# Prefix heads interleaved with the first pass's heads, transposes and routing steps placed ahead of the query product, one score product a tile

### Which function is being tuned?

```python
x = x + attention(layernorm(x))          # x: 4 x 4096 x 2048
x = x + mixture_of_experts(layernorm(x))
# attention, 16 heads of 128, weights Wq, Wk, Wv, Wo of 2048 x 2048
q = silu(x @ Wq.T);  f = sigmoid(x @ Wk.T);  log_f = log_sigmoid(f);  v = x @ Wv.T
k = 1.0 - exp(log_f)
A = cumsum(log_f)                        # inside a chunk of 64 tokens
def step(S, chunk):
    q_dec, k_dec = qc * exp(Ac), kc * exp(-Ac)
    scores = where(tril, q_dec @ k_dec.T, 0.0)
    o = scores @ vc + q_dec @ S
    k_rem = kc * exp(A_last - Ac)
    return exp(A_last) * S + k_rem.T @ vc, o
y = rmsnorm(o) @ Wo.T
# mixture: softmax gate over 8 experts, the best 2 of them, and one shared expert;
# each is (silu(x @ w1.T) * (x @ w3.T)) @ w2.T with 1024 inner columns
```

### What was edited?

- Steps alternate: prefix head 0, own head 0 of the first pass, prefix head 1, and so on for 32 steps; both steps of a pair use one load of `wk`, and each pair of heads one load of `wv`. The prefix has its own transposed input `xpT` and value buffers `vp`; all seven input tiles are normalized and transposed ahead of the loop or at its start.
- Layer-norm transposes of the next pass (`pe_ln`) and the routing steps (`pe_left`) stand ahead of the query product of the next head on TensorE, on ScalarE ahead of the state scaling, and on VectorE the routing steps stand ahead of the state update.
- The scores of a 128-token tile are one product of 128 x 128 in place of two. The unused quarter could overflow, so the scan starts each chunk with 2^-32, and the mask, `G` and a new copy `Gs` carry the factors 2^64 back.
- SyncE clears `xs` in groups of five stores spread over the 32 steps. GpSimd issues weight loads two heads ahead for a pair.

```diff
+SMALL = 2.0 ** -32
+BACK = 2.0 ** 64
...
+QH = [(g % 2, g // 2) for g in range(32)] + [(g // 16, g % 16) for g in range(32, NG)]
...
+for _g, (_q, _h) in enumerate(QH):
+    _u = None
+    if _q == 0 and _h % 2 == 1 and _h < 15:
+        _u = (0, _h // 2 + 1)
+    elif _q and _h % 2 == 0 and _h < 14:
+        _u = (_q, _h // 2 + 1)
+    elif 0 < _q < 4 and _h == 14:
+        _u = (_q + 1, 0)
+    if _u:
+        VAT[_g] = _u
+        VU.append(_u)
+VN = {u: i for i, u in enumerate(VU)}
...
+    return g // 2 if g < 32 else g - 16
...
+    return j if q < 2 else (q - 1) * 8 + j
...
+        self.xp = [at("xp%d" % i, [128, D], BF16, 32768 + 4096 * i) for i in range(7)]
+        self.xpT = at("xpT", [128, 16, PRE], BF16, 98304)
+        self.vp = [at("vp%d" % i, [128, 3, 256], BF16, 110592 + 1536 * i) for i in range(2)]
...
+        self.Gs = at("Gs", [128, 2, 4], F32, o + 5216)
...
+        q, i = QH[g][0], w_index(g)
         w = 384 if q == 0 else 512
-        t.wait_ge(self.d_wk[g % 2], 16 * (g // 2 + 1))
+        t.wait_ge(self.d_wk[i % 2], 16 * (i // 2 + 1))
         t.wait_ge(self.a_ln, 2 * (ln_index(q, 3 if q else 2) + 1))
...
-                           self.xT[q % 2][:, k, 0:w], start=(k == 0), stop=(k == 15))
+            ins = t.matmul(self.ps[:, b, 0:w], self.wk[i % 2][:, k * 128:(k + 1) * 128],
...
-                        t.wait_ge(self.d_wv[k // 8], 16 * (J + 1))
+                        t.wait_ge(self.d_wv[k // 8], 16 * (v_index(q, j) + 1))
...
+                                   self.x_of(q)[:, k, i * 128:(i + 1) * 128],
...
             self.pe_ln(t, 0, i, self.xp[i])
-        self.pe_v(t, 0)
+        self.pe_v(t, 0, 0)
         self.pe_k(t, 0)
-        for g in range(NG):
-            q, h = g // 16, g % 16
-            J = g // 2
+        for i in range(4):
+            self.pe_ln(t, 1, i, self.xp[3 + i])
+        self.pe_v(t, 1, 0)
+        for g, (q, h) in enumerate(QH):
             nt = 4 if q else 3
-            vt = self.v[J % 2]
+            vt = self.v_of(q, h // 2)
             vc = (h % 2) * 128
+            nextq = g + 1 < NG and QH[g + 1][0] > 0
             if g + 1 < NG:
                 self.pe_k(t, g + 1)
-            if g > 16:
+            if g and QH[g - 1][0]:
                 self.pe_ss(t, g - 1)
             t.wait_ge(self.v_kd, g + 1)
...
                 t.wait_ge(self.v_qt, own(g))
-                if g > 16:
-                    t.wait_ge(self.v_mask, own(g - 1))
+                if own(g) > 1:
+                    t.wait_ge(self.v_mask, own(g) - 1)
                 for i in range(4):
                     c = i * 128
-                    t.matmul(ps[0:64, 3, c:c + 64], self.kd[:, c:c + 64],
-                             self.qt[g % 2][:, c:c + 64], start=True, stop=True)
-                    ins = t.matmul(ps[:, 3, c + 64:c + 128], self.kd[:, c:c + 128],
-                                   self.qt[g % 2][:, c + 64:c + 128], start=True, stop=True)
+                    ins = t.matmul(ps[:, 3, c:c + 128], self.kd[:, c:c + 128],
+                                   qt[:, c:c + 128], start=True, stop=True)
                 ins.then_inc(self.t_sc, 1)
-            if 16 <= g + 1 < NG:
+            if h in (2, 5, 8, 11) and 0 < q < 4:
+                self.pe_ln(t, q + 1, h // 3, self.xb)
+            if q >= 2 and 1 <= h <= 3:
+                self.pe_left(t, q - 1, h, self.take)
+            if nextq:
                 self.pe_q(t, g + 1, 0)
             t.wait_ge(self.a_kT, g + 1)
-            t.wait_ge(self.a_v, 2 * J + 2)
+            t.wait_ge(self.a_v, 2 * VN[q, h // 2] + 2)
             if g:
-                t.wait_ge(self.v_T, t_count(g - 1, (4 if g > 16 else 3) - 1))
+                t.wait_ge(self.v_T, TC[g])
             for i in range(nt):
                 ins = t.matmul(ps[:, 5, i * 128:(i + 1) * 128], self.kT[:, i * 128:(i + 1) * 128],
                                vt[:, i, vc:vc + 128], start=True, stop=True)
             ins.then_inc(self.t_u, 1)
-            if 16 <= g + 1 < NG:
+            if nextq:
                 self.pe_q(t, g + 1, 1)
-            if h % 2 == 0 and J + 1 < 40:
-                self.pe_v(t, J + 1)
-            if h in (2, 5, 8, 11) and q < 4:
-                self.pe_ln(t, q + 1, h // 3, self.xb)
+            if g in VAT:
+                self.pe_v(t, VAT[g][0], VAT[g][1])
             if h == 0 and q >= 2:
                 self.pe_wo_block(t, q - 1)
             if q:
                 t.wait_ge(self.v_mask, own(g))
                 t.wait_ge(self.a_sp, 4 * own(g))
...
                     ins = t.matmul(ps[:, 6, c:c + 128], self.Sp[:, c:c + 128],
-                                   self.qt[g % 2][:, c:c + 128], start=False, stop=True)
+                                   qt[:, c:c + 128], start=False, stop=True)
                 ins.then_inc(self.t_o, 1)
-            if q >= 2 and 1 <= h <= 3:
-                self.pe_left(t, q - 1, h, self.take)
...
+        nt = 4 if q else 3
+
+        if q == 0 and j >= 2:
+            a.wait_ge(self.t_u, 2 * (2 * j - 3) + 1)
+        elif q and v_index(q, j) >= 2:
+            a.wait_ge(self.t_o, 2 * v_index(q, j) - 2)
...
+            self.act_ln(a, 1, i)
+        self.act_v(a, 1, 0)
+        for g, (q, h) in enumerate(QH):
             nt = 4 if q else 3
-            if g > 16:
...
+            if h in (2, 5, 8, 11) and 0 < q < 4:
+                self.act_ln(a, q + 1, h // 3)
+            if q >= 2 and 1 <= h <= 3:
+                self.act_left(a, q - 1, h)
             if q:
-                a.wait_ge(self.v_G, g + 1)
-                a.wait_ge(self.v_T, t_count(g - 16, (3 if g < 32 else 4) - 1))
...
                     a.mul(self.Sp[:, i * 128:(i + 1) * 128], src,
-                          self.G[:, g % 2, i:i + 1]).then_inc(self.a_sp, 1)
-            if 16 <= g + 1 < NG:
+                          self.Gs[:, g % 2, i:i + 1]).then_inc(self.a_sp, 1)
+            if g + 1 < NG and QH[g + 1][0]:
...
+            if g in VAT:
...
-            if h in (2, 5, 8, 11) and q < 4:
-                self.act_ln(a, q + 1, h // 3)
...
-            if q >= 2 and 1 <= h <= 3:
-                self.act_left(a, q - 1, h)
...
+        v.scalar_tensor_tensor(Gt[:, 0:1], self.ql[:, q % 2, h:h + 1], BACK, first[:, 0:1], OP.mult, OP.mult)
+        v.scalar_tensor_tensor(Gt[:, 1:nt], end[:, 0:nt - 1], BACK, first[:, 1:nt], OP.mult, OP.mult)
         v.tensor_copy(self.ql[:, (q + 1) % 2, h:h + 1], end[:, nt - 1:nt]).then_inc(self.v_G, 1)
+        v.wait_ge(self.v_G, g + 1)
+        v.tensor_scalar(self.Gs[:, g % 2, 0:nt], Gt[:, 0:nt], BACK, None, OP.mult)
         if g:
             v.wait_ge(self.t_kT, g)
-        if g > 16:
+        if g and own(g - 1):
...
         v.memset(self.AB[:, :], 0.0).then_inc(self.v_cst, 1)
         v.wait_ge(self.v_cst, 1)
-        v.memset(self.part(self.rst, 0, [[65, 16]]), 1.0)
-        v.memset(self.mask[0:64, 64:128], 1.0)
...
         self.dve_gates(v, 0)
         self.dve_chain(v, 0)
...
+            if q >= 2 and 1 <= h <= 3:
+                self.dve_left(v, q - 1, h)
...
                 self.dve_chain(v, g + 1)
...
+            if h in (1, 4, 7, 10) and 0 < q < 4:
...
             if h == 0 and q >= 2:
...
         self.dve_ffn(v)
...
-    def pool_wk(self, p, g):
-        if g >= 2:
-            p.wait_ge(self.t_k, g - 1)
-        p.dma_start(self.wk[g % 2][:, :], self.wk_t[g % 16, :, :]).then_inc(self.d_wk[g % 2], 16)
-
-    def pool_wq(self, p, g):
-        if g >= 18:
-            p.wait_ge(self.t_q, own(g - 2))
-        p.dma_start(self.wq[g % 2][:, :], self.wq_t[g % 16, :, :]).then_inc(self.d_wq[g % 2], 16)
-
-    def pool_wv(self, p, J):
-        if J:
-            p.wait_ge(self.t_v, 2 * J)
+    def pool_wk(self, p, i):
+
+        if i >= 2:
+            p.wait_ge(self.t_k, 2 * (i - 2) + 2 if i - 2 < 16 else i - 2 + 17)
+        p.dma_start(self.wk[i % 2][:, :], self.wk_t[i % 16, :, :]).then_inc(self.d_wk[i % 2], 16)
+
+    def pool_wq(self, p, i):
+        if i >= 2:
+            p.wait_ge(self.t_q, i - 1)
+        p.dma_start(self.wq[i % 2][:, :], self.wq_t[i % 16, :, :]).then_inc(self.d_wq[i % 2], 16)
+
+    def pool_wv(self, p, i, n):
+
+        if i:
+            p.wait_ge(self.t_v, 2 * (n + 1))
         for hf in range(2):
             p.dma_start(self.wv[:, 2048 * hf:2048 * (hf + 1)],
-                        self.wv_t[J % 8, :, 2048 * hf:2048 * (hf + 1)]).then_inc(self.d_wv[hf], 16)
+                        self.wv_t[i % 8, :, 2048 * hf:2048 * (hf + 1)]).then_inc(self.d_wv[hf], 16)
...
...
-        self.pool_wv(p, 0)
+        self.pool_wv(p, 0, 0)
         self.pool_wk(p, 0)
+        for i in range(4):
+            p.dma_start(self.xp[3 + i][:, :], self.x_own[i * 128:(i + 1) * 128, :]).then_inc(self.d_xp[3 + i], 16)
+        self.pool_wq(p, 0)
         self.pool_wk(p, 1)
-        self.pool_wv(p, 1)
-        self.pool_wk(p, 2)
-        self.pool_xb(p, 1, 0)
-        for g in range(NG):
-            q, h = g // 16, g % 16
-            if g + 3 < NG:
```

(147 more changed lines are left out.)

50 lines of the change are left out of this document (25 added, 25 removed).

### What does the profiler show before the change?

How to read it: one execution, slowest core, us unless ns; L and a number is a source line. 1 busy time by engine, 2 the same in 40 slices (tenths; PEclk the granted TensorE clock), 3 DMA queues, 4 the chain that set the end, 5 groups by cost and what they waited for, 6 DMA issues and landing times.

```text
span 2697.3 us, 44412 instructions; the slowest of 8 cores (2684.6 to 2697.3 us)
## 1 busy us (share of the span) xinstructions
PE 2440.7 (90%) x16048; PEld 1453.4 (54%) x16048; DVE 1055.4 (39%) x2094; ACT 713.3 (26%) x1354; POOL 341.5 (13%) x571
## 2 busy tenths in 40 slices
PE   4678677988899899989988999999999999999976
PEld 3455444545564555545644447666675676665432
DVE  4555334565654655555553131211211111111356
ACT  2434333234541554234422101111111112111000
POOL 1111011011110211011111101101111011011220
PEclk9889888999999999999989999999999999999988
DMA  6779999667764876568689779697797897989987
GB/s 125 133 133 203 217 221 160 137 188 141 135 116 141 184 123 116 126 169 154 109 166 250 192 213 171 144 177 161 148 186 161 154 179 154 187 164 230 225 290 263
DMA packets 114876, 461.77 MB, mean 171 GB/s; under 512 B 12880, under 2 KB 12896, under 8 KB 104416
## 3 DMA queue, kind: packets, MB, share of 16 engines
q0 software_dynamic: 81248, 295.25, 62.3%
q1 hardware_dynamic: 33408, 163.59, 17.5%
HBM read 611.39 MB, written 109.05 MB: 267 GB/s over the span
## 4 chain that ended last, share of the span: by engine, by line
PE 71%; DMA 13%; DVE 9%; issue 4%; ACT 2%; DVEq 0%; SPq 0%; POOL 0%; ACTq 0%; POOLq 0%
PE ps L573 25%; PE ps L600 13%; PE ps L378 10%; PE ps L386 8%; PE ps L352 5%; DMA wv<-wv_t 5%; PE ps L363 4%; DVE FW L882 3%; DMA out<-acc 3%; DMA out<-y 2%; PE ps L538 1%; DVE Tt L918 1%; DMA xb<-x_own 1%; PE ps L484 1%; DMA gg<-eo,idx 1%
## 5 line engine op out<-in xcount | busy, mean ns | idle before, releaser
L573 PE MATMUL ps<-xg,wr 128*128 128x320 bf16 x4096 | 557.7, 299 | 0.0
L573 PEld LDWEIGHTS ps<-xg,wr 128*128 128x128 bf16 x4096 | 400.8, 98 | 156.9
L352 PE MATMUL ps<-xT,wk 128*128 128x512 bf16 (+1 forms) x1280 | 296.2, 388 | 39.4 <-DVE qt L930 36.3
L378 PE MATMUL ps<-wv,xT 128*128 128x256 bf16 x2432 | 297.5, 287 | 23.2 <-DMA wv<-wv_t 21.2
L378 PEld LDWEIGHTS ps<-wv,xT 128*128 128x128 bf16 x2432 | 248.6, 103 | 73.0 <-issue 26.8
L600 PE MATMUL ps<-wr,gb 128*128 128x512 bf16 x1280 | 277.6, 379 | 1.0 <-DVE gb L1138 1.0
L830 ACT ACTIVATE sil<-ps 128x320 bf16<-128x320 f32 (+1 forms) x160 | 75.0, 469 | 706.3 <-PE ps L573 643.0
L1138 DVE TENSOR_TENSOR gb<-sil,ps 128x320 bf16<-128x320 bf16 x128 | 62.4, 488 | 492.3 <-PE ps L573 492.3
L1281 POOL DMA_DIRECT2D wr<-w_t x240 | 127.4, 544 | 965.4 <-PE ps L573 564.4
L363 PE MATMUL ps<-xT,wq 128*128 128x512 bf16 x1024 | 242.0, 379 | 0.0
L386 PE MATMUL ps<-wo,ob 128*128 128x512 bf16 x1024 | 227.3, 381 | 0.5
(11 more groups left out here) (143 smaller groups left out, 2346.0 us busy)
## 6 DMA issues: line engine op xcount, KB each, us to landing
wr<-w_t POOLq DMA_DIRECT2D x240, 512.0 KB, 21.8
wv<-wv_t POOLq DMA_DIRECT2D x80, 512.0 KB, 9.0
wk<-wk_t POOLq DMA_DIRECT2D x80, 512.0 KB, 9.6
wq<-wq_t POOLq DMA_DIRECT2D x64, 512.0 KB, 7.4
xs<-x2T SPq DMA_DIRECT2D x40, 512.0 KB, 50.1
y1d<-y SPq DMA_DIRECT2D x20, 1024.0 KB, 3.9
xst<-xs SPq DMA_DIRECT2D x40, 512.0 KB, 16.6
eo<-eos SPq DMA_DIRECT2D x40, 512.0 KB, 3.3
```

The lines of the kernel that those rows point to most:

```text
L352: ins = t.matmul(self.ps[:, b, 0:w], self.wk[g % 2][:, k * 128:(k + 1) * 128], self.xT[q % 2][:, k, 0:w], start=(k == 0), stop=(k == 15))
L378: ins = t.matmul(self.ps[:, b, (i % 2) * 256:(i % 2 + 1) * 256], self.xT[q % 2][:, k, i * 128:(i + 1) * 128], self.wv[:, k * 256:(k + 1) * ...
L573: ins = t.matmul(ps[:, bk, 0:w], self.wr[c % NRING][:, k * 128:(k + 1) * 128], rhs, start=(k == 0), stop=(k == 15))
```

### What were the times without the change?

| what | value |
|---|---|
| median of the timed runs | 2697.24 us |
| the profiled execution's own time | 2698.84 us |
| its span, slowest core | 2697.3 us |
| spans of the 8 cores | 2684.6 to 2697.3 us |
| mean granted TensorE clock | 0.965 to 0.968 |
| TensorE busy | 2440.7 us (90%) |
| VectorE busy | 1055.4 us (39%) |
| ScalarE busy | 713.3 us (26%) |
| HBM read, written | 611.39 MB, 109.05 MB |
| chain that ended last | PE 71%, DMA 13%, DVE 9%, issue 4% |

### What was predicted before the run?

The prediction took full DMA engines to starve TensorE in the first own pass. Minus 75 us there and minus 30 us in the three later passes, rounded to minus 100, gave 2597 us, range 2560 to 2645.

### What happened to the run time?

Change in run time: -2.9%.

The changed kernel takes 2617.24 us (median; 2616.12 to 2621.83) against 2697.32 us before: ratio 0.9707, 95% interval 0.9688 to 0.9726, so 79 us or 2.9% faster. Some executions of most kernels here ran at a lower granted clock on one die or both and took longer (the kernel before 2989.74 us at clocks down to 0.836), and all ratios leave those out. The profiled execution has a span of 2620.3 us on its slowest core, the others 2596.9 to 2619.1 us, at granted clocks of 0.966 to 0.975.

A forecast was written before the change was run, and what follows sets the result against it.

The forecast's parts named there:

- the first own pass was bound by its DMA queue: First own pass: full DMA engines (1.02) starve TensorE; sharing weight loads drops 16.8 MB or 110 us of queue time.
- Its price of a megabyte on the queue: Software queue in the first own pass: 29.33 MB in 81.5% of 235 us, 6.5 us per MB.
- minus 75 us up to the end of the first own pass: Prefix stage and first own pass, alternated and sharing weight loads: 400 us in place of 475.
- a later pass's 92% busy share: Alternating stretch: 341 us of TensorE work, less the scores, take 371 us at the next stretch's 92%.
- 28 us for the longer start and the pairs without a value product: Alternating stretch: 28 us added for four more tiles normalized before the loop and pairs where the gate chain decides.
- minus 4 us a pass net: Three later passes: transposes and routing steps ahead of the query product cut waits, less VectorE routing delay; 4 us a pass.
- 10 removed, 6 given back: Later passes, per pass: about 10 us of TensorE waits go; routing ahead of VectorE's state update costs perhaps 6 us.
- minus 19 us: Later passes: eight score products become four, saving 0.4 us a head, 19 us in 48 heads.
- minus 30: Three later passes: reordering and fewer score products, less added VectorE delay, net minus 30 us with the clock as it is.
- rounding 105 to 100: Whole kernel: minus 75 us early and minus 30 us in the later passes, rounded to minus 100.

### Why was the prediction right in sign and range, and where its terms were off?

The forecast was 2597 us with a range of 2560 to 2645; 2617 us was measured, 79 us less than before (by the ratio) in place of 100.

**Main cause: the first own pass was bound by its DMA queue, and the change relieves it.** The forecast said so, and the runs show it: leaving out the 16 key and 8 value loads (two halves each, 16.8 MB) of that pass in the old order, nothing else, takes 60 us (ratio 0.9779) and moves the first store of the attention output from 523.7 to 464.0 us (medians of the eight cores, here and below). Of that, 43.2 us are idle time of TensorE and 16.2 us are busy time, the same matmuls at a mean granted clock of 0.95 in place of 0.91. The forecast took the work as fixed and had no term for the second. Its price of a megabyte on the queue, 6.5 us, held: 6.5 us with the loads issued again in the changed kernel, and 6.4 to 6.9 us on the cores of the changed kernel itself.

**The step that was mis-sized: minus 75 us up to the end of the first own pass; 51 us were measured at the first store (52.8 on the slowest cores).** The forecast took the work of TensorE, 341 us, at a later pass's 92% busy share, on the ground that the larger head's products fill the waits for the gate chain (the steps from the key product to `kd`, `kT` and the scaled state `Sp`), and added 28 us for the longer start and the pairs without a value product. By 420 us TensorE had been busy 320.8 us, less than the 341 of the forecast, and idle 99 us, where the forecast's 400 us leave 59. In the trace the alternating stretch is 83% busy, at a clock of 0.92, and the waits for `kd`, `kT` and `Sp` are 44.9 us. With everything of the change but the alternation the kernel takes 2597.54 us (0.9623), 23 us less than the changed one, all of it ahead of the first store. There the alternation saves 13.5 us of waits for `kd` and `kT` and 5.7 us for weights, but costs 22.9 us of waits for `Sp` and the query's `qt`, 10.1 us of waits for the input tiles and 9.4 us of longer matmuls. Alternation by itself is thus a cost, which the forecast had in part in its 28 us; it pays because it lets two heads share one load.

**The bytes were counted as the whole remedy, and the spreading was not.** With the 16.8 MB of loads that the change saves issued again into the changed kernel only 15 to 19 us came back, for 110 us of queue time: the prefix stage had idle DMA time and now shares it. Spreading the 40 clearing stores alone, in the old order, moved the first store by 21.6 us. So fewer bytes and evenly spread bytes are two ways to relieve the same queue, and their gains don't add.

**The order in the later passes: minus 4 us a pass net was forecast (10 removed, 6 given back), about 12 in all; 25 us were measured with transposes and routing steps moved ahead of the query product and nothing else.** Of these, 18.7 us lie between the first and the last store and 2.6 us ahead of the first, for which the sum had no term; the rest is not placed. In two passes 27.8 us of TensorE's waits went and 14.7 us came, so 13.9 and 7.4 us a pass where 10 and 6 were forecast; the difference, 6.6 us a pass, is what the stores show.

**The scores: minus 19 us was forecast; with one score product a tile alone 13 us (ratio 0.9953) were measured.** Less of the saved product time arrived, because the score product and the head's output then wait longer for `qt` and `Sp`; four such waits went from 36.1 to 54.3 us in two passes.

**The later passes came out by luck in part.** The whole change takes 30.0 us from the time between the first and the last store, and the forecast had minus 30. Its two terms were off in opposite ways: 12 us for the order where 18.7 were measured there, 19 us for the scores where 14.2 were. The miss of the total is that of the first stage, and rounding 105 to 100 made it 5 us smaller.

**The sum.** In ratios turned to us of the kernel before: fewer loads 60, order 25, scores 13 make 97; all of them with the clearing spread measured 102, so within intervals of about 4 to 6 us each the parts add up. What the spread clearing adds once the loads are gone is not shown: the totals leave 5 us for it, the first stores (464.0 us with fewer loads, 450.5 us with the rest as well) leave up to 13.5. The alternation takes 23 of the 102 back and leaves 79.

### What carries over to other kernels?

Weigh a stage by its DMA share as well as its busy share: a stage at 1.0 behind one at 0.8 can be relieved by dropping bytes or by moving them forward, and the two remedies overlap. Relieving it gives more than the waits for data that the trace names: here 60 us, where those waits were 23, as later waits shrank and the same matmuls ran shorter. Don't count on a second stream of work to fill the waits of a chain when both streams pass through the same chain in program order: here it saved 13.5 us of waits in one stream and cost 22.9 us in the other. Price it from a run of the same parts without the interleaving. Where few buffers are taken in program order, look for the product that wants the buffer of one not yet read, and put short independent work between them: here that alone was worth 25 us.

### What did the runs show of the hardware?

With the engines full (a DMA share of about 1.0), converting loads (float32 to bf16) cost 6.4 to 6.7 us of all 16 engines per MB written, on all cores of the kernel before, of that with the clearing stores spread, and of the changed one with the loads issued again; all queues together moved 186 to 201 GB/s. In the prefix stage of the kernel before, at shares of 0.75 to 0.87 and with hardly any other traffic, a megabyte cost 5.6 to 6.5 us. Unexpected was how little a full queue can hurt: at a share of 1.01 over 350 us, with landing times of weights of 24 to 28 us in place of 7 to 10, TensorE waited 15.2 us for weights (7.2 to 15.7 us on the eight cores) and the first store came 21 us later.
